# Four-layer cross-attention block: ten weight slots, four staging buffers, seven probability buffers, held first loads and new job orders

## The diff under test

The weights go into 10 slots instead of 12: `ff_1` shares the slots of `sa_q` and `ca_q`, and `sa_o` and `ff_2` share those of `sa_v`. There are four staging buffers instead of two, and the first four blocks (instead of six) are staged in other tiles, all in the probability ring, which has seven buffers instead of five. SyncE issues seven of the first weight loads only after a named TensorE job is done (`START_AFTER`). The loads of bias and norm rows from the third on are issued by ScalarE instead of SyncE, and reach 112 partitions instead of 128 (128 in the last). All five lists of jobs have a new order, and the PSUM banks of the jobs are new; the set of matmuls, softmaxes and splits is the same.

```diff
@@ -39,14 +39,18 @@
 
 ROW_G, ROW_B, ROW_OUT = range(3)
 
-SLOT = {"sa_q": 0, "ca_q": 0, "sa_k": 2, "ca_o": 2, "sa_v": 4, "ff_1": 4, "sa_o": 6, "ff_2": 6, "ca_k": 8, "ca_v": 10,
-        "l1_r": 0, "l1_n": 1, "l1_p": 10, "l1_u": 11}
-SLOTS = 12
-STAGES = 2
-OWN_STAGE = 6
-
-K_RING, P_RING = 5, 5
+SLOT = {"sa_q": 0, "ca_q": 0, "ff_1": 0, "sa_k": 2, "ca_o": 2, "sa_v": 4, "sa_o": 4, "ff_2": 4, "ca_k": 6, "ca_v": 8,
+        "l1_p": 8, "l1_u": 9, "l1_r": 0, "l1_n": 1}
+SLOTS = 10
+STAGES = 4
+OWN_STAGE = 4
+
+K_RING, P_RING = 5, 7
 SOFTMAXES = 4 + HP * B
+
+START_AFTER = {("w", 0, "sa_k", 0): ("v", 0, 0, 0), ("w", 0, "sa_k", 1): ("v", 0, 0, 4), ("w", 0, "sa_q", 1): ("v", 0, 1, 4),
+               ("w", 0, "sa_v", 0): ("qk", 0, 0), ("w", 0, "ca_k", 0): ("qk", 0, 1), ("w", 0, "sa_v", 1): ("qk", 0, 3),
+               ("w", 0, "ca_k", 1): ("qk", 0, 5)}
 
 OUTPUT = {"sa_o": SA, "ca_o": CA, "ff_2": FF}
 
@@ -68,149 +72,150 @@
 
 
 PE_WORDS = (
-    "v.0.0.2:0 v.0.0.4:1 v.0.1.4:2 v.0.0.0:3 v.0.1.5:4 turn.0.0:5 v.0.0.5:0 turn.0.1:1 v.0.0.1:6 v.0.0.3:5 qk.0.0:1 "
-    "qk.0.3:7 qk.0.1:3 qk.0.2:6 qk.0.5:1 qk.0.4:3 qk.0.7:5 qk.0.6:7 ss.0.0:2 ss.0.1:6 ss.0.2:4 sv.0.1.1:0 sv.0.0.1:1 "
-    "ss.0.3:2 sv.0.1.0:0 st.0.0:4 sv.0.0.0:1 k.0.0:0 k.0.1:4 k.0.2:5 st.0.1:6 st.0.2:0 st.0.3:2 sp.0.0:4 sp.0.1:6 "
...
+    "v.0.0.0:0 v.0.0.4:1 v.0.1.4:2 v.0.0.1:3 v.0.0.5:0 turn.0.1:4 turn.0.0:5 v.0.1.5:6 v.0.0.3:7 v.0.0.2:3 qk.0.0:5 "
+    "qk.0.1:4 qk.0.3:6 qk.0.5:4 qk.0.7:7 qk.0.2:4 qk.0.4:6 qk.0.6:1 ss.0.0:4 ss.0.1:6 ss.0.2:2 sv.0.1.1:1 sv.0.1.0:0 "
+    "ss.0.3:4 sv.0.0.1:1 st.0.0:6 sv.0.0.0:0 k.0.0:6 k.0.1:7 st.0.1:4 sp.0.0:1 k.0.2:0 st.0.2:4 st.0.3:2 sp.0.1:7 "
+    "sp.0.2:4 sp.0.3:5 y.0.0.0.0.4:1 y.0.0.0.4.8 y.0.0.1.0.4:7 y.0.0.1.4.8 k.0.3:1 v.0.1.1:4 turn.1.0:5 v.0.1.3:7 "
...
 ACT_WORDS = (
-    "warm.Exp.s ctx.0 wh.0.ca_v.0 ctx.1 wh.0.ca_v.1 wh.0.sa_q.0 v.0.0.2 v.0.0.4 turn.0.0 wh.0.sa_k.0 turn.0.1 "
-    "v.0.0.1 wh.0.sa_k.1 v.0.0.0 wh.0.sa_q.1 wh.0.sa_v.0 qk.0.3 qk.0.0 v.0.0.3 wh.0.ca_k.0 wh.0.sa_v.1 qk.0.4 "
...
+    "warm.Exp.s ctx.0 wh.0.ca_v.0 ctx.1 wh.0.ca_v.1 wh.0.sa_q.0 turn.0.0 turn.0.1 wh.0.sa_k.0 wh.0.sa_q.1 "
+    "wh.0.sa_k.1 qk.0.1 qk.0.3 wh.0.sa_v.0 v.0.1.4 v.0.0.4 v.0.0.2 qk.0.2 wh.0.sa_v.1 qk.0.4 qk.0.6 wh.0.ca_k.1 "
+    "wh.0.ca_k.0 ss.0.0 ss.0.1 ss.0.3 ss.0.2 k.0.1 st.0.1 wh.0.sa_o.0 ot.0.0.0 st.0.2 wh.0.sa_o.1 ot.0.0.1 ot.0.0.2 "
+    "ot.0.0.3 wh.0.ca_q.1 wh.0.ca_o.0 wh.0.ca_q.0 k.0.0 v.0.1.1 wh.0.ca_o.1 turn.1.1 turn.1.0 v.0.1.2 rows.2 q.0.0 "
+    "v.0.1.3 q.0.1 k.0.3 s.0.0 s.0.2 s.0.1 k.0.5 k.0.6 s.0.4 s.0.3 k.0.7 t.0.0 t.0.2 wh.0.ff_1.0 s.0.5 s.0.6 s.0.7 "
...
 POOL_WORDS = (
-    "pow.0.0 pow.0.1 bias.0.0 wl.0.ca_k.0 wl.0.sa_v.1 wl.0.ca_k.1 bias.0.1 pow.1.0 pow.1.1 bias.1.0 wl.1.ca_v.1 "
-    "wl.0.ff_1.0 wl.1.sa_q.0 bias.1.1 wl.1.sa_q.1 wl.1.ca_k.0 pow.2.0 pow.2.1 bias.2.1 wl.1.sa_k.0 bias.2.0 pow.3.0 "
...
+    "pow.0.1 pow.0.0 wl.0.ca_k.1 bias.0.0 bias.0.1 wl.0.ca_k.0 wl.0.sa_o.0 pow.1.0 pow.1.1 wl.0.ca_q.0 bias.1.1 "
+    "wl.0.ca_o.0 bias.1.0 wl.0.ca_o.1 wl.0.ff_1.0 wl.1.ca_v.1 pow.2.0 bias.2.0 pow.2.1 bias.2.1 wl.1.sa_q.1 pow.3.0 "
...
 SP_WORDS = (
-    "ctx.0 w.0.ca_v.0 ctx.1 w.0.ca_v.1 x rows.0 w.0.sa_q.0 w.0.sa_k.0 w.0.ca_k.0 w.0.sa_k.1 w.0.sa_q.1 cols "
-    "w.0.sa_v.0 w.0.sa_v.1 w.0.ca_k.1 rows.1 rows.2 w.0.sa_o.0 w.0.sa_o.1 w.0.ca_q.0 w.0.ca_q.1 w.0.ca_o.0 "
-    "w.0.ca_o.1 w.1.ca_v.0 w.1.ca_v.1 w.0.ff_1.0 w.0.ff_1.1 w.0.ff_2.0 w.0.ff_2.1 w.1.sa_q.0 w.1.sa_q.1 w.1.ca_k.0 "
-    "rows.3 w.1.ca_k.1 w.1.sa_k.0 w.1.sa_k.1 rows.4 w.1.sa_v.0 w.1.sa_v.1 w.1.sa_o.0 rows.5 w.1.sa_o.1 w.1.ca_q.0 "
...
+    "ctx.0 w.0.ca_v.0 ctx.1 w.0.ca_v.1 x rows.0 w.0.sa_q.0 w.0.sa_k.0 w.0.sa_k.1 w.0.sa_q.1 w.0.sa_v.0 w.0.ca_k.0 "
+    "w.0.sa_v.1 cols w.0.ca_k.1 w.0.sa_o.0 w.0.sa_o.1 w.0.ca_q.0 w.0.ca_q.1 w.0.ca_o.0 rows.1 w.0.ca_o.1 w.1.ca_v.0 "
+    "w.1.ca_v.1 w.0.ff_1.0 w.0.ff_1.1 w.0.ff_2.0 w.0.ff_2.1 w.1.sa_q.0 w.1.sa_q.1 w.1.ca_k.0 w.1.ca_k.1 w.1.sa_k.0 "
+    "w.1.sa_k.1 w.1.sa_v.0 w.1.sa_v.1 w.1.sa_o.0 w.1.sa_o.1 w.1.ca_q.0 w.1.ca_q.1 w.1.ca_o.0 w.1.ca_o.1 w.2.ca_v.0 "
...
@@ -397,8 +402,7 @@
 
     VS = VC[0:T, 1, 0:2 * INNER].rearrange("p (b n) -> p b n", b=B)
     craw = [VC[:, 1, b * 2 * SP:(b + 1) * 2 * SP].rearrange("p (a s) -> p a s", a=2) for b in range(B)]
-    stages = [P[:, :, :].rearrange("p r n -> p (r n)")[:, n * BLK:(n + 1) * BLK] for n in range(4)]
-    stages += [VC[:, 1, 2 * BLK:3 * BLK], kT[:, :, :].rearrange("p f t -> p (f t)")[:, HP * T2 - BLK:HP * T2]]
+    stages = [P[:, :, :].rearrange("p r n -> p (r n)")[:, n * BLK:(n + 1) * BLK] for n in range(OWN_STAGE)]
     stages += [stage[:, n, :] for n in range(STAGES)]
     Gf = qT
     OTh = Gh[:, :, :].rearrange("p f (a t) -> p (f a) t", a=2)
@@ -464,6 +468,12 @@
     def await_rows(eng, e):
         eng.wait_ge(rows_loaded[e % 2], 16 * (e // 2 + 1))
 
+    def load_rows(eng, e):
+
+        n = 128 if e == EVENTS - 1 else T
+        eng.dma_start(RW[0:n, e % 2, :, :].rearrange("p k d -> p (k d)"), rows_in[e:e + 1, :].broadcast_to([n, 3 * D])) \
+            .then_inc(rows_loaded[e % 2], 16)
+
     with es:
         block = es.enter_context(nc.Block())
 
@@ -481,20 +491,14 @@
                     sp.dma_start(craw[b].rearrange("p a s -> p (a s)"), ctx_t[b]).then_inc(ctx_in[b], 16)
                 elif kind == "w":
                     n = W_AT[job[1:]]
+                    if job in START_AFTER:
+                        ahead = START_AFTER[job]
+                        sp.wait_ge(ready[ahead[0]], PE_NTH[ahead])
                     if stage_use(n) > 1:
                         sp.wait_ge(w_split[stage_of(n)], stage_use(n) - 1)
                     sp.dma_start(stages[stage_of(n)], weights[n]).then_inc(stage_in[stage_of(n)], 16)
                 elif kind == "rows":
-                    e = job[1]
-                    if e >= 2:
-                        sp.wait_ge(ln_xn, max(DVE_NTH["norm", e - 2, b] for b in range(B)))
-                        sp.wait_ge(bias_added, max(POOL_NTH["bias", e - 2, b] for b in range(B)))
-                    sp.dma_start(RW[:, e % 2, :, :].rearrange("p k d -> p (k d)"),
-                                 rows_in[e:e + 1, :].broadcast_to([128, 3 * D])).then_inc(rows_loaded[e % 2], 16)
-                elif kind == "rin":
-                    sp.wait_ge(ready["p"], PE_NTH["p", L - 1, 2 * HP - 1])
-                    sp.dma_start(RI.rearrange("p k d -> p (k d)"),
-                                 rows_in[EVENTS + 1:EVENTS + 2, 0:2 * D].broadcast_to([T, 2 * D])).then_inc(in_rows, 16)
+                    load_rows(sp, job[1])
                 elif kind == "store":
                     b = job[1]
                     sp.wait_ge(y_done, DVE_NTH["out", b])
@@ -843,7 +847,7 @@
 
                 act.wait_ge(max_ready, MAXED[job])
                 if job[:2] == ("ss", 0):
-                    for n in range(4):
+                    for n in range(OWN_STAGE):
                         await_block(act, *WEIGHTS[n][1:])
                 for n, (p, s, least, total) in enumerate(heads):
                     last = nc.scalar.activation(p, s, ACT.Exp, bias=least, scale=scale, accum_out=total)
@@ -855,7 +859,16 @@
                 if holder_of(job) in HELD:
                     bank = bank_of(job)
                     o = ps[:, bank, :]
-                if kind == "ctx":
+                if kind == "rows":
+                    e = job[1]
+                    act.wait_ge(ln_xn, max(DVE_NTH["norm", e - 2, b] for b in range(B)))
+                    act.wait_ge(bias_added, max(POOL_NTH["bias", e - 2, b] for b in range(B)))
+                    load_rows(nc.scalar, e)
+                elif kind == "rin":
+                    act.wait_ge(ready["p"], PE_NTH["p", L - 1, 2 * HP - 1])
+                    nc.scalar.dma_start(RI.rearrange("p k d -> p (k d)"),
+                                        rows_in[EVENTS + 1:EVENTS + 2, 0:2 * D].broadcast_to([T, 2 * D])).then_inc(in_rows, 16)
+                elif kind == "ctx":
                     b = job[1]
                     act.wait_ge(ctx_in[b], 16)
                     copy(CT[:, b, 0, :], craw[b][:, 0, :])
@@ -875,8 +888,6 @@
                 elif kind == "qk":
                     _, l, hp = job
                     act.wait_ge(ready[kind], PE_NTH[job])
-                    if l == 0 and hp >= 3:
-                        await_block(act, *WEIGHTS[5][1:])
                     nc.scalar.activation(qT[:, hp, :], o[:, 0:T2], ACT.Copy, scale=-SCALE)
                     copy(kT[:, hp, :], o[:, T2:2 * T2]).then_inc(freeing(job), 1)
                 elif kind == "sv":
@@ -935,8 +946,6 @@
                     _, l, b, n = job
                     vc = n // 2 * INNER + n % 2 * 512
                     act.wait_ge(ready[kind], PE_NTH[job])
-                    if (l, b) == (0, 1) and n >= 4:
-                        await_block(act, *WEIGHTS[4][1:])
                     copy(VC[0:KC, b, vc:vc + 512], o[0:KC, :]).then_inc(freeing(job), 1)
                 elif kind == "warm":
 
@@ -1048,8 +1057,6 @@
```

(4 more changed lines are left out.)

## What the kernel has to compute

```python
for i in range(4):                                   # x: 2 x 112 x 256 per core, context: 2 x 375 x 192
    h = _ln(x, ln1_g[i], ln1_b[i])
    q, k, v = jnp.split(h @ w_qkv[i], 3, axis=-1)    # 256 -> 3 x 1024, 16 heads of 64
    x = _mha(_heads(q), _heads(k), _heads(v)) @ w_sa_o[i] + b_sa_o[i] + x
    h = _ln(x, ln2_g[i], ln2_b[i])
    q = h @ w_q[i]
    k, v = jnp.split(context @ w_kv[i], 2, axis=-1)
    x = _mha(_heads(q), _heads(k), _heads(v)) @ w_ca_o[i] + b_ca_o[i] + x
    h = _ln(x, ln3_g[i], ln3_b[i])
    x = jax.nn.gelu(h @ w_ff1[i] + b_ff1[i], approximate=False) @ w_ff2[i] + b_ff2[i] + x
# then one gated update of the states x (112 per batch element) by the context tokens:
tok = ctx @ W_proj + b_proj
routed = softmax(x tok^T / 16) @ tok
ps_n, in_n = _ln(x), _ln(routed)
u, r = sigmoid([ps_n, in_n] @ W_u + b_u), sigmoid([ps_n, in_n] @ W_r + b_r)
cand = tanh([r * ps_n, in_n] @ W_n + b_n)
out = _ln((1 - u) * x + u * cand)
```

## The kernel as it stood

| | value |
|---|---|
| time, median of 3 | 535.82 us (535.15 to 537.71) |
| profiled execution | 535.71 us |
| span of the slowest core in the profile | 533.6 us |
| spans of the 8 cores | 527.9 to 533.6 us |
| PE busy | 504.5 us, 95% of the span |
| PE weight load busy | 436.6 us, 82% |
| DVE busy | 388.8 us, 73% |
| ACT busy | 340.5 us, 64% |
| POOL busy | 158.3 us, 30% |
| weight loads into the two `stage` buffers | 78, of 512 KB, median 3.8 us from issue to landing |

### One profiled run, no edit

The page is one execution under the profiler, slowest core; times in us unless marked ns, Lnnn a source line. Parts: engine busy times, 40 slices in busy tenths (PEclk is TensorE's granted clock), DMA queues, the critical chain, the costliest instruction groups (busy, mean ns, idle before and its releaser), DMA issues.

```text
span 533.6 us, 12545 instructions; the slowest of 8 cores (527.9 to 533.6 us)
## 1 busy us (share of the span) xinstructions
PE 504.5 (95%) x4260; PEld 436.6 (82%) x4260; DVE 388.8 (73%) x775; ACT 340.5 (64%) x893; POOL 158.3 (30%) x217
## 2 busy tenths in 40 slices
PE   1999999999899999999999999999999999999983
PEld 1888887879897877889988988788998878789963
DVE  3659879796557869986648777987648758876686
ACT  3679487864439657776537758875559648773431
POOL 0170130434014244242534413341344044003130
PEclk9999999999899999999999999999999999999998
DMA  8535443321433213321343132431341323200200
GB/s 225 196 109 148 135 144 120 110 80 41 149 109 119 75 50 115 120 80 41 111 148 120 54 118 56 152 119 41 94 155 61 120 79 109 72 2 1 88 1 18
DMA packets 15118, 51.83 MB, mean 97 GB/s; under 512 B 1808, under 2 KB 2032, under 8 KB 15056
## 3 DMA queue, kind: packets, MB, share of 16 engines
q1 hardware_dynamic: 15056, 51.03, 30.1%
HBM read 50.79 MB, written 0.23 MB: 96 GB/s over the span
## 4 chain that ended last, share of the span: by engine, by line
PE 81%; DVE 7%; issue 4%; DMA 3%; POOL 2%; ACT 1%; DVEq 0%; SPq 0%; POOLq 0%; ACTq 0%
PE ps L567 11%; PE ps L734 9%; PE ps L553 8%; PE ps L758 8%; PE ps L555 7%; PE ps L554 7%; PE ps L594 5%; PE ps L595 5%; PE ps L600 5%; PE ps L657 3%; DMA stage<-weights 2%; PE ps L574 2%; PE ps L582 2%; PE ps L581 2%; PE ps L573 2%
## 5 line engine op out<-in xcount | busy, mean ns | idle before, releaser
L529 POOL TENSOR_TENSOR w_low<-stage,w_high 128x256 fp32r<-128x256 f32 x152 | 114.2, 785 | 170.8 <-ACT w_high L840 166.8
L849 ACT ACTIVATE probs<-ps,minus_max 112x112 f32<-112x112 f32 (+1 forms) x258 | 116.2, 497 | 30.6 <-DVE minus_max L1067 27.4
L840 ACT ACTIVATE w_high<-stage 128x1024 fp32r<-128x1024 f32 x78 | 83.0, 1071 | 29.0 <-DMA stage<-weights 19.8
L516 POOL TENSOR_TENSOR rstd<-var_eps,minus_half 112x1 f32<-112x1 f32 x30 | 21.5, 716 | 178.3 <-DVE var_eps L985 178.3
L1067 DVE TENSOR_REDUCE minus_max<-ps 112x2 f32<-112x750 f32 x64 | 58.0, 931 | 11.7 <-PE ps L734 11.2
L567 PE MATMUL ps<-ident,probs 112*125 112x112 f32 (+1 forms) x518 | 63.7, 270 | 2.6 <-DVE probs L1085 1.3
L567 PEld LDWEIGHTS ps<-ident,probs 112*125 112x125 f32 (+1 forms) x518 | 59.7, 175 | 7.4 <-issue 5.4
L594 PE MATMUL ps<-hT_high,w_high 128*128 128x224 f32 x256 | 64.4, 277 | 0.7 <-issue 0.5
L595 PE MATMUL ps<-hT_high,w_low 128*128 128x224 f32 x256 | 63.8, 275 | 0.0
L849 ACT ACTIVATION_READ_ACCUMULATOR probs<-ps,minus_max 112x1 f32 x258 | 60.7, 238 | 0.0
L1001 DVE TENSOR_TENSOR w_low<-stage,w_high 128x1024 fp32r<-128x1024 f32 x40 | 49.4, 1238 | 15.1 <-ACT w_high L840 15.1
(11 more groups left out here) (134 smaller groups left out, 1077.0 us busy)
## 6 DMA issues: line engine op xcount, KB each, us to landing
stage<-weights SPq DMA_DIRECT2D x78, 512.0 KB, 3.8
event_rows<-rows SPq DMA_DIRECT2D x14, 384.0 KB, 5.1
probs<-weights SPq DMA_DIRECT2D x4, 512.0 KB, 9.5
values<-ctx_t SPq DMA_DIRECT2D x2, 376.0 KB, 5.5
values<-weights SPq DMA_DIRECT2D x1, 512.0 KB, 12.6
kT<-weights SPq DMA_DIRECT2D x1, 512.0 KB, 13.2
X<-x SPq DMA_DIRECT2D x1, 224.0 KB, 8.7
values<-rows SPq DMA_DIRECT2D x1, 224.0 KB, 4.2
```

Source lines behind the costliest of these rows:

```text
L529: last = nc.gpsimd.tensor_tensor(WL[:, slot_of(n), cc], stages[stage_of(n)][:, cc], WH[:, slot_of(n), cc].bitcast(F32), ALU.subtract)
L840: return nc.scalar.activation(o, i, ACT.Copy)
L849: last = nc.scalar.activation(p, s, ACT.Exp, bias=least, scale=scale, accum_out=total)
```

## Expected

The prediction took TensorE to bound the kernel, so only its idle time could be won: 0.5 + 2.0 - 0.3 = 2.2 us, from 535.8 to 533.6 us, with a range of 528.5 to 539.5 us.

## Measured

The edit hardly moved the run time (+0.39%).

| | before | after |
|---|---|---|
| median of 20 runs | 536.87 us | 538.51 us |
| ratio of after to before | | 1.0039, 95% interval 1.0025 to 1.0054 |
| profiled execution | 535.71 us | 538.23 us |
| span of the slowest core in the profile | 533.6 us | 536.4 us |

The account below looks back on a forecast made before the run.

Parts of the forecast that it names:

- TensorE bounds the kernel, and only its idle time can be won: Whole kernel: TensorE is busy for 504.5 of 533.6 us with unchanged matmuls, so only its idle 29 us can be won.
- The start wins 0.5 us, since the holds only take competition away: First loads: first block and context stay the first two loads; holding later ones only removes competition behind them, winning 0.5 us.
- The longer rings, the stages and the orders close half of the 4 us of idle time between 100 and 200 us: 2 us: Between 100 and 200 us: seven probability buffers and four stages let softmaxes and weights run further ahead, winning 2 us.
- Ten slots cost 0.3 us, and the tail 0: Splits between feed-forward and self-attention, plus ScalarE's waits ahead of row loads, cost 0.3 us; gated update's chain is unchanged: 0.
- The way to the other side: Three later layers: TensorE waits for one split each behind shared slots, 6.9 us in all, giving 540.5 us; slower: 0.21.

## Looking back

### Why the prediction was wrong

The prediction was 533.6 us, 2.2 us faster than before; measured was 2.1 us slower (ratio 1.0039, 1.0025 to 1.0054). The main cause is the new order of the jobs in the first 64 us, together with the holds: job lists in which TensorE, and the engines that feed it, wait for work that stood just in time before. With the old order of the start put back into the changed kernel, and no holds, it took 533.29 us beside 535.97 us of the kernel before: a ratio of 0.9952 (0.9934 to 0.9969) instead of 1.0039. The new start so costs 0.9%, 4.7 us (1.0039 / 0.9952; about 3.5 to 5.9 us by the two intervals), and the rest of the change wins 0.5%.

Point by point:

- **TensorE bounds the kernel, and only its idle time can be won.** This led astray for the start. What was missed is that idle time can also be added: on the slowest core TensorE stood still for 0.1 us between 20 and 40 us before, and for 2.4 us after (0.1 to 0.3 us and 0.2 to 1.2 us on the other cores). The forecast treated a stretch without idle time as one in which nothing can happen, where it was a stretch in which every job was just in time.
- **The start wins 0.5 us, since the holds only take competition away.** This is the step that failed. The first weight block landed at 7.2 us with and without the holds, TensorE's first matmul started at 9.8 us before and after (medians of the cores), and x landed no sooner with the holds (12.5 us) than without (12.3 us) or before (11.9 us). Nothing was won, and the lists behind the loads weren't priced at all: in place of the 0.5 us won stands a loss of some 4 to 5 us. TensorE's qk matmuls began at 23.6 us instead of 21.5 us, and the norm behind the first self-attention came 4.3 us late.
- **The longer rings, the stages and the orders close half of the 4 us of idle time between 100 and 200 us: 2 us.** The size is near, the place is shown only in part. With the old start put back the kernel was 2.6 us faster than before, but 1.0 us of this was there at the norm behind the first self-attention (58.6 us, before 59.6 us). By the starts of its matmuls TensorE lost 3 us less in the cross-attention and feed-forward of layer 0, up to about 146 us. By its busy time, which the forecast went by, the idle time between 100 and 200 us fell from 3.8 to 3.0 us in the changed kernel (medians of the cores), stayed at 3.8 us with the old start put back, and on the slowest core rose from 4.0 to 4.3 us. Which of the rings, stages and orders does it was not separated.
- **Ten slots cost 0.3 us, and the tail 0.** Small terms, which no run took apart. From the last norm of layer 3 on, TensorE lost 0.7 us more after (5.5 to 6.2 us); it also had 12 more of its 4260 matmuls left to do there.
- **The way to the other side** was named as splits behind the shared slots in layers 1 to 3, at 540.5 us. On the slowest core one wait for a split is new there, of 0.6 us in the self-attention of layer 1. From there to the last norm the change loses 0.9 + 0.3 us by one choice of TensorE's usual pace, and wins 1 us by another. The time came out on the side of that rival, but not for its reason.

How the start loses its time was followed in part. What is one fault in a list shows as several waits elsewhere, since each engine takes its jobs in order:

- VectorE takes the statistics of x ahead of two splits that TensorE needs sooner. x lands at 13.2 us on the slowest core, VectorE stands still for 3.29 us until then, and TensorE waits 1.23 and 0.78 us behind it. With the statistics moved behind the splits both waits were gone, and the kernel came to 1.0023 (1.0001 to 1.0046), which by itself can't be told from 1.0039. The page "Perfetto Trace Analysis" of the Trainium skill, section "Tensor Engine Instruction (MATMUL, LD_WEIGHTS)", calls the queues of VectorE, ScalarE and GpSimd strictly first in, first out; the trace agrees: in the changed kernel the rounded halves were there at 9.97 and 13.47 us, and the splits, behind the statistics, began at 14.16 and 16.23 us.
- The held load of the second `sa_v` block starts when the third qk job is done and lands at 34.2 us instead of 29.0 us; ScalarE waits 3.16 us for it with the copies of two other qk jobs behind, and TensorE's scores wait 2.4 us. With the holds taken away and nothing else changed, the kernel came to 1.0032 (1.0010 to 1.0054), which can't be told from 1.0039 either; with both repairs to 1.0005 (0.9982 to 1.0029).
- GpSimd splits a weight block while VectorE scales the first softmax: 1.37 to 3.40 us in the changed kernel and 3.38 us with the start repaired in three places (the statistics, the holds, the order of the softmaxes), instead of 1.09 us. The page "SBUF — State Buffer" of the Trainium skill, section "Who interferes with whom", says that a VectorE instruction with two inputs in SBUF contends with a GpSimd instruction that reads SBUF, and the slower run of exactly such an instruction agrees. With that split moved ahead as a fourth edit, the scaling took 1.09 us again on all 8 cores and the phase's last matmul of probabilities by values came 0.8 us sooner; the ratio, 1.0007 (0.9993 to 1.0021), didn't show it.
- The order of ScalarE's softmaxes made ScalarE wait, and yet changed alone it gave 1.0036 (1.0021 to 1.0051).

With all four edits the changed kernel stays at 1.0007, and so 0.5%, some 3 us, above the 0.9952 with the whole old start. This part is more than half of the start's price, and its cause stays open, since no run took it apart. Three waits of its trace aren't there with the old start. TensorE waits 1.0 us on all 8 cores for ScalarE's last exponentials, because the transposes of the second softmax have the PSUM bank (a part of the memory that TensorE writes to) in which the scores of the fourth still lie. It waits up to 1.8 us for VectorE's copy of a value block; before, ScalarE made four of the early copies that VectorE has after. And VectorE waits up to 1.77 us for the second load of bias and norm rows, which SyncE issues only at 53.4 us, with 1.05 to 1.07 us of TensorE's time behind it on four cores, among them the slowest. What taking them away would give is not shown.

### What to carry to other kernels

A stretch in which the bounding engine never waits is where a reordering can cost most: read there what each new list puts ahead of a job that was just in time, above all a job that waits for a load. Where an order and several resources change at once, the start, or any stretch whose set of jobs is the same in both, can be put back whole in one experiment; it gives the price of that stretch at once, where single repairs each uncovered the next wait and recovered only part. Look through the list of loads and the PSUM banks in the same way: a small load behind one that waits for a buffer, or a bank whose last reader comes late, holds up jobs that are ready. And an engine's idle time of 2 us in front of a job, as in the softmax order here, is no loss until the job behind it is shown to move the end.

### What the runs showed of the hardware

A VectorE `TENSOR_TENSOR` of 112 x 896 with both inputs in SBUF (the core's memory for tiles) took 3.38 us instead of 1.09 us beside GpSimd's work. It is recorded from 38.67 us on. GpSimd's addition of a bias row was then running (38.29 to 39.02 us), and its subtractions followed without a pause: three ran at their usual 0.72 to 0.73 us each, and only the fourth was stretched, to 1.58 us. So several GpSimd instructions in a row kept VectorE off, also those that are recorded as starting later than VectorE's; the excess is about that of three of them (3.38 - 1.09 = 2.29 us, 3 x 0.73 = 2.19 us). The duration in the profile then holds the time for which the instruction was kept off. The same page of the Trainium skill, "SBUF — State Buffer", section "Who interferes with whom", says of VectorE's two-port modes that whoever issues first gets the shared pair for the whole instruction and the other fully blocks. For this instruction, which the page says has no such mode, the trace agrees on the block; that VectorE, once recorded as started, keeps the other off for the whole instruction is not what it shows. VectorE's `TENSOR_REDUCE` from PSUM (1.08 us) and its copies from PSUM weren't slower beside the same GpSimd instructions.

The holds on seven loads did not make an earlier load land sooner: the first block landed at 7.2 us with and without them, the second at 11.8 us with them and 11.6 us without (11.1 us before).
